# A language-model tower: another order for the gate chain, the turned FFN sum in its own bank

### What is the reference?

```python
# recurrence: S=2048 positions as 16 tiles of 128 sequences; 8 steps of a sequence lie in a tile
q = sum_norm(elu(q) + 1); k = sum_norm(elu(k) + 1); rk = softmax(rk)
W = W + (bt * (vt - W @ kt)) (x) kt          # first memory, gives z
q_rec = softmax(h)
R = R + (rbt * (rvt - R @ rkt)) (x) rkt      # second memory
h = zt + R @ q_rec                           # 8 steps, each needs the one before
x = x + out_W @ hs
# mixture of 16 experts, two chosen
f = layernorm(x)
top2 = top_k(f @ gate_w + gate_b); g = softmax(top2)
y = f + sum_e g_e * (relu(f @ w1[e] + b1[e]) @ w2[e] + b2[e])
out = x + layernorm(y)
```

### Which lines change?

VectorE's order becomes: tail with mix and dot woven in, back with delta, rk_prep, gates with rk_sum, two steps of elu, then init, r_dot and r_delta; the rest of elu goes into the recurrence. TensorE and ScalarE handle two of the four key pairs ahead of the gate logits and two behind the gates' transpose. The turned y goes to `y_ps` and has a semaphore of its own. Two more expert slots run ahead of the recurrence (10, with 7 inside).

```diff
-KEYS1 = [("oT", 0)] + [("kq", i) for i in range(6)]
-XF = [("xfT", 0), ("xfT", 1)]
-KEYS2 = [("kq", 6), ("kq", 7)]
-GT = [("gT", 0)]
+KEYS1 = [("oT", 0)] + [("kq", i) for i in range(4)]
+BACK2 = [("xfT", 0), ("xfT", 1), ("gT", 0)]
+KEYS2 = [("kq", i) for i in range(4, 8)]
-SLOTS_BESIDE = [1, 1, 2, 1, 2, 1, 1, 0]
+SLOTS_BESIDE = [1, 1, 1, 1, 1, 1, 1, 0]
-BACK_FIRST = 10
+ELU_AT = {2: 1, 6: 2}
...
 # VectorE, tail(t)
-                dve.wait_ge(vec_full, t * 3 + 3)
-                a.did(V.tensor_tensor(cen[:], vec_ps[:].rearrange("p (b d) -> p b d", b=ROWS), xf[:], ALU.add))
+                dve.wait_ge(y_back, t + 1)
+                a.did(V.tensor_tensor(cen[:], y_ps[:].rearrange("p (b d) -> p b d", b=ROWS), xf[:], ALU.add))
 # VectorE, iteration(t)
-                starting = init(t)
-                small = chain(mix(t), dot(t), delta(t), islice(starting, 1), rk_sum(t), starting, r_dot(t), r_delta(t))
                 keys = iter(() if last else elu(t + 1))
+                changes = delta(t)
                 if first:
+                    run(chain(mix(t), dot(t), changes))
+                    run(rk_prep(t))
                     run(islice(keys, 2))
+                    run(rk_sum(t))
+                else:
+                    mixing = chain(mix(t), dot(t))
+                    if not second:
+                        weave(tail(t - 2), mixing, 1)
+                    run(mixing)
+                    weave(back(t - 1), changes, 1)
+                    run(changes)
                     run(rk_prep(t))
-                else:
-                    if not second:
-                        run(tail(t - 2))
-                    before = back(t - 1)
-                    weave(islice(before, BACK_FIRST), small, 1)
-                    next(keys, None)
-                    weave(before, small, 1)
-                    next(keys, None)
-                    run(rk_prep(t))
-                    weave(gates(t - 1), small, 1)
-                run(small)
-                run(keys)
+                    summing = rk_sum(t)
+                    weave(gates(t - 1), summing, 1)
+                    run(summing)
+                    run(islice(keys, 2))
+                run(chain(init(t), r_dot(t), r_delta(t)))
...
-                for _ in halves[0]:
+                for k, _ in enumerate(halves[0]):
                     next(halves[1], None)
+                    for _ in range(ELU_AT.get(k, 0)):
+                        next(keys, None)
                     next(after, None)
                 run(halves[1])
+                run(keys)
                 run(after)
...
 # TensorE, h_turned(t): ahead of writing vec_ps
-                    pe.wait_ge(v_did["tail"], (t - 1) * STEPS["tail"] + 1)
+                    pe.wait_ge(v_did["gates"], (t - 1) * STEPS["gates"] + 1)
 # TensorE, gate_logits(t): between the transposes of xf and the logits
-                if not last:
-                    keys(t + 2, 3)
 # TensorE, experts, first slot: ahead of writing y_ps
-                        wait(pe, y_copied, t)
+                        if not is_first(t):
+                            pe.wait_ge(v_did["tail"], (t - 1) * STEPS["tail"] + 1)
 # TensorE, y_turned(t)
-                pe.wait_ge(v_did["gates"], t * STEPS["gates"] + 1)
-                    mm = T_.transpose(vec_ps[:, q * P:(q + 1) * P], ysb[:, q * P:(q + 1) * P], ident[:])
-                mm.then_inc(vec_full, 1)
+                    mm = T_.transpose(y_ps[:, q * P:(q + 1) * P], ysb[:, q * P:(q + 1) * P], ident[:])
+                mm.then_inc(y_back, 1)
 # TensorE, iteration(t); ScalarE's iteration is reordered alike
-                    for p in range(3):
+                    for p in range(2):
                         keys(t + 1, p)
                 if not first:
-                    gate_logits(t - 1, last)
+                    gate_logits(t - 1)
+                if not last:
+                    for p in range(2, 4):
+                        keys(t + 1, p)
+                if not first:
                     experts(t - 1, 0, FFN_BEFORE)
-                else:
-                    keys(t + 1, 3)
                 recurrence(t, last)
```

More of the change, by code:

```diff
@@ L91, in ring_order @@
 def ring_order(back, own, ahead):
-    return BACK1 * back + OWN * own + KEYS1 * ahead + XF * back + KEYS2 * ahead + GT * back + AHEAD * ahead
+    return BACK1 * back + OWN * own + KEYS1 * ahead + BACK2 * back + KEYS2 * ahead + AHEAD * ahead
 FULL = ring_order(True, True, True)
@@ L349, in build @@
         y_copied = sem("y_copied")
+        y_back = sem("y_back")
         z_summed = [sem(f"z_summed{i}") for i in range(2)]
@@ L877, in back @@
                 a = stage("back", t)
-                dve.wait_ge(vec_full, t * 3 + 1)
+                dve.wait_ge(vec_full, t * 2 + 1)
                 a.did(V.tensor_tensor(hb[:], of_tile(t), vec_ps[:].rearrange("p (b d) -> p b d", b=ROWS), ALU.add))
@@ L889, in gates @@
                 rk_bc = rank[:].unsqueeze(1).broadcast_to([P, ROWS, E])
-                dve.wait_ge(vec_full, t * 3 + 2)
+                dve.wait_ge(vec_full, t * 2 + 2)
                 a.did(V.tensor_copy(lg[:, 0], vec_ps[:, 0:ROWS * E].rearrange("p (b e) -> p b e", b=ROWS)))
@@ L1192, in h_turned, with gate_logits @@
                 mm.then_inc(vec_full, 1)
-            def gate_logits(t, last):
+            def gate_logits(t):
                 done(pe, "back", t + 1)
@@ L1318, in _ @@
             h_turned(NT - 1)
-            gate_logits(NT - 1, True)
+            gate_logits(NT - 1)
             experts(NT - 1)
@@ L1489, in iteration @@
                 rk_exps(t)
-                if not last:
-                    keys_taken(t + 1, 3)
                 if not first:
                     gates_taken(t - 1)
+                if not last:
+                    for p in range(2, 4):
+                        keys_taken(t + 1, p)
+                if not first:
                     experts(t - 1, 0, FFN_BEFORE)
```

### What does the profiler show before the change?

One profiled execution on the slowest core, in us unless ns is written; L12 is line 12 of the kernel. 1 busy time (PEld: TensorE's weight loads), 2 busy tenths in 40 slices (PEclk: granted clock), 3 DMA queues, 4 the chain that ended last, 5 costly groups with the idle time before them and its releaser, 6 DMA issues.

```text
span 3225.6 us, 42670 instructions
## 1 busy us (share of the span) xinstructions
PE 2024.7 (63%) x13746; PEld 1273.2 (39%) x13746; DVE 2261.6 (70%) x5152; ACT 899.6 (28%) x1920; POOL 363.4 (11%) x261
## 2 busy tenths in 40 slices
PE   2864648576574748567474847657483865748475
PEld 1442534334251624435252534426152442526151
DVE  1563976877777686776777787776787677777782
ACT  0343223233232223232232323222232322223112
POOL 0000002020202002020201102020100202020112
PEclk9875669788786859687685878777695867768697
DMA  2000001020201001020201102020100102010102
GB/s 64 1 0 14 8 21 45 9 57 15 55 17 52 19 21 39 12 57 15 53 18 28 33 14 54 14 55 16 46 24 16 44 13 55 16 49 21 44 13 60
DMA packets 101067, 97.36 MB, mean 30 GB/s; under 512 B 38878, under 2 KB 67839, under 8 KB 100609
## 3 DMA queue, kind: packets, MB, share of 16 engines
q1 hardware_dynamic: 100834, 94.33, 11.4%
HBM read 80.64 MB, written 13.63 MB: 29 GB/s over the span
## 4 chain that ended last, share of the span: by engine, by line
PE 40%; issue 21%; DVE 17%; ACT 10%; DMA 5%; POOL 5%; SPq 3%; ACTq 0%; DVEq 0%; POOLq 0%
PE h_ps L1220 15%; POOL gx L487 5%; DMA gb<-g_rows 4%; PE ring_ps L1091 4%; PE ring_ps L1123 4%; PE l_pair L1258 3%; PE vec_ps L1190 2%; PE y_ps L1271 2%; PE l_pair L1154 2%; SPq L383 2%; ACT hT L1470 2%; DVE rdots L759 2%; DVE prod L839 2%; ACT kqT L1415 1%; ACT exT L1427 1%
## 5 line engine op out<-in xcount | busy, mean ns | idle before, releaser
L487 POOL TENSOR_TENSOR gx<-xT,gb 128x512 f32<-128x512 f32 x256 | 362.7, 1419 | 2842.5 <-DMA gb<-g_rows 2113.0
L819 DVE TENSOR_TENSOR zprod<-dots,u 128x128 f32<-128x128 f32 (+7 forms) x256 | 199.3, 800 | 365.8 <-PE h_ps L1220 363.9
L1258 PE MATMUL l_pair<-gx,w 64*128 64x512 f32 x1024 | 321.2, 703 | 185.2 <-POOL gx L487 145.4
L1220 PE MATMUL h_ps<-zprod,ident 128*128 128x128 f32 x2304 | 363.3, 325 | 40.8 <-DVE zprod L819 40.5
L1220 PEld LDWEIGHTS h_ps<-zprod,ident 128*128 128x128 f32 x2304 | 338.3, 234 | 98.2 <-issue 48.8
L1470 ACT ACTIVATE hT<-l_pair 128x1024 f32<-128x1024 f32 x256 | 263.0, 1027 | 408.2 <-PE l_pair L1258 408.2
L1220 PE MATMUL h_ps<-prod,ident 128*128 128x128 f32 x2304 | 318.3, 299 | 74.4 <-DVE prod L858 74.4
L1220 PEld LDWEIGHTS h_ps<-prod,ident 128*128 128x128 f32 x2304 | 302.9, 213 | 83.7 <-DVE prod L858 83.7
L1091 PE MATMUL ring_ps<-slowT,oT 64*128 64x256 f32 (+1 forms) x768 | 208.3, 502 | 146.0 <-ACT exT L1429 113.6
L1271 PE MATMUL y_ps<-hT,w 128*64 128x512 f32 x1024 | 290.1, 646 | 0.1
L839 DVE TENSOR_TENSOR prod<-rk,eh 128x384 f32<-128x384 f32 (+6 forms) x224 | 257.8, 1191 | 15.6 <-ACT eh L1506 12.6
(11 more groups left out here) (194 smaller groups left out, 2966.4 us busy)
## 6 DMA issues: line engine op xcount, KB each, us to landing
gb<-g_rows SPq DMA_DIRECT2D x256, 256.0 KB, 3.9
gram_rows<-exT SPq DMA_DIRECT2D x512, 16.0 KB, 1.8
raw<-gram_rows SPq DMA_DIRECT2D x128, 64.0 KB, 2.3
out_h<-h_all SPq DMA_DIRECT2D x16, 256.0 KB, 3.8
kqT<-in_dft SPq DMA_DIRECT2D x1, 1536.0 KB
w<-in_L_ffn_w SPq DMA_DIRECT2D x3, 512.0 KB
g_rows<-gT SPq DMA_DIRECT2D x16, 64.0 KB, 1.5
prod<-in_phase SPq DMA_DIRECT2D x1, 873.0 KB
```

What stands on the lines that cost most here:

```text
L487: pool.tensor_tensor(gx[e % 2][:], xT[:], gb[slot][:, e % CHUNK, :], ALU.mult).then_inc(gx_ready, 1)
L819: a.did(V.tensor_tensor(zprod[:, hh, 0:m, :], dots[:, hh, 0:m, ROWS + i].unsqueeze(3).broadcast_to([P, HH, m, DH]), u[:, hh, 0:m, :], ALU. ...
L1220: mm = T_.matmul(h_ps[half][:, 0:HH * DH], ident[:], src[:, half * HH:(half + 1) * HH, j, :], start=(j == 0 and not last), stop=(j == m - ...
L1258: mm = T_.matmul(l1_ps[a], w1[rows, e, :], gx[e % 2][rows, :], start=True, stop=True)
```

### How long did it take before?

| | before |
|---|---|
| time, median of 3 runs | 3233.92 us (3203.94 to 3239.64) |
| the profiled execution: its time / its span | 3227.52 us / 3225.6 us |
| busy PE (matmul) / PEld | 2024.7 us (63%) / 1273.2 us (39%) |
| busy DVE | 2261.6 us (70%) |
| busy ACT / POOL | 899.6 us (28%) / 363.4 us (11%) |
| chain that ended last | PE 40%, issue 21%, DVE 17%, ACT 10%, DMA 5%, POOL 5% |

### What was expected?

Between recurrences a single chain across all engines was taken to bound the kernel, no engine being full. Per iteration 6 + 15 - 6 + 4 - 2 = 17 us, times 15 iterations 255 us: 2975 us, range 2890 to 3090.

### Did it help?

Change in run time: -7.9%.

The changed kernel takes 2974.68 us (median of 4 runs, 2959.61 to 2978.65), where the kernel before took 3233.18 us (4 runs). The ratio is 0.921, 95% interval 0.9155 to 0.9265. Its profiled execution took 2971.65 us with a span of 2969.9 us.

A forecast was written before the change was run, and what follows sets the result against it.

The forecast's parts named there:

- Logits earlier: Ahead of the gate logits: the third key pair and the fourth's matmuls go behind them, about 6 us saved per iteration.
- Shorter gates: In the gates, 25.3 us before: with only rk_sum beside them an estimated 10 us, so 15 us saved per iteration.
- From g to the recurrence, two more expert slots: Between g and the recurrence: two more slots at 3.0 us each cost 6 us per iteration.
- the late key pairs fit beside the gate DMA: Behind the gates: the two key pairs moved there fit beside the DMA; no time of their own in the sum.
- The dot products, forecast to be just hidden: Behind the gates: with init and r_delta about 26 us, just hidden beside DMA and experts (about 38 us); GpSimd may slow them.
- The recurrence: Inside the recurrence: about 4 us return for the two slots moved ahead, elu costs about 2 us.
- Elu: The elu work moved inside the recurrence costs about 2 us per iteration.
- The way to slower: Ahead of the recurrence: VectorE, slowed beside GpSimd, arrives last; 28 us against 21, 3340 us; chance of slower 0.03.

### Why was the prediction right?

The forecast was 2975 us and the median is 2974.68 us. That it was met to within a microsecond is luck, as the terms below show; also, 255 us off the median of 3233.92 us are 2979 us, not 2975. That the change gains, and that the gates give most of it, is not luck. The main cause, outright: VectorE ran the recurrence's starting values and long dot products between the steps of the gate chain, for which TensorE, GpSimd and the gate DMA were waiting, and then sat idle itself while the experts ran. Put behind the gates, they fill that idle time. With these alone woven back into the gates, the otherwise changed kernel took 3185.41 us, 1.1% faster than before instead of 7.9%; with these alone moved in the kernel before, it took 3082.8 us, 4.1% faster.

Step by step, means per tile from the traces:

- Logits earlier because only two key pairs stand ahead of them: forecast 6 us, measured 6.5 us (35.45 to 29.00). With the old key order put back, and with it the two elu steps that stood in back, the kernel took 3036.64 us, so this part is worth about 62 us in all, net of what VectorE gives back. About 1.1 of the 6.5 us is TensorE's clock. This stretch ran at a mean granted clock either of 0.52 to 0.61 or of 0.77 to 0.87, from one tile to another; at the lower it took 37.7 us before and 32.3 us in the changed kernel, at the higher 30.5 and 25.1 us. That is 5.4 us at either; but before 4 of the 13 stretches had the higher one, in the changed kernel 6.
- Shorter gates: forecast 15 us, by estimating 10 us for what was left; measured 16.4 us (24.87 to 8.43). It is the largest term.
- From g to the recurrence, two more expert slots: forecast 6 us later, measured 5.2 us (31.95 to 37.12). That the late key pairs fit beside the gate DMA held: GpSimd's first product came 7.8 us after the start of g on average, 7.9 us before.
- The dot products, forecast to be just hidden beside the gate DMA and the experts: nearly so. Where VectorE had waited 14.95 us for TensorE at the recurrence's start, now TensorE waits 1.86 us for VectorE's second product, 1.3 us on average. With the slots put back to 8 ahead, TensorE waited 1.80 us for VectorE already at the first.
- The recurrence: forecast 4 us shorter for the two slots that left it and 2 us longer for elu (the elementwise step of the next tile's keys) that came in, so 2 us shorter; measured 0.7 us longer (89.29 to 90.03). This is the step that was off. From the third of its eight steps on, where the two slots had stood, the recurrence is 3.9 us shorter (77.0 to 73.1), about as forecast; but its first two steps are 4.6 us longer: the third starts 12.3 us behind the first sum before and 17.0 us behind it in the changed kernel. Elu came out at more than 2 us: with the dot products woven back into the gates, where VectorE comes early and elu stays inside, the third step starts after 15.4 us, 3.0 us later than before. VectorE's late arrival had no price in the sum: with the dot products alone moved in the kernel before, where elu stays ahead, it starts after 15.7 us, 3.4 us later. What TensorE's lower clock in the recurrence (mean granted clock 0.874, before 0.905) adds to this was not separated. With the two slots put back inside, the recurrence took 6.0 us more (96.06).

The sum of the measured terms is 6.5 + 16.4 - 5.2 - 0.7 = 17.0 us (the copy of the logits gives 0.1 back), against 17 forecast. So the total came out closer than its terms, by luck: the gains from gates, logits and slots came out 2.7 us larger than forecast, the recurrence 2.7 us worse.

The way to slower named in the prediction was that VectorE, slowed beside GpSimd by half of the 26 us that it gives to init, the dot products and r_delta, arrives last. Its mechanism is there, at about a quarter of the size. VectorE's rows of the kernel before (busy us, mean ns of one, idle before):
```profile
L759 DVE TENSOR_REDUCE rdots<-hs 128x56 f32<-128x1792 f32 (+6 forms) x112 | 136.1, 1215 | 1.3
...
L795 DVE TENSOR_TENSOR hs<-rdots 128x48 f32<-128x48 f32 (+2 forms) x96 | 22.6, 236 | 5.6 <-DVE rdots L762 2.8
```
and of the changed kernel:
```profile
L755 DVE TENSOR_TENSOR hs<-rk 128x1792 f32<-128x1792 f32 (+6 forms) x112 | 153.1, 1367 | 4.9
L759 DVE TENSOR_REDUCE rdots<-hs 128x56 f32<-128x1792 f32 (+6 forms) x112 | 136.6, 1220 | 3.9
...
L795 DVE TENSOR_TENSOR hs<-rdots 128x48 f32<-128x48 f32 (+2 forms) x96 | 62.9, 655 | 5.6 <-DVE rdots L762 2.8
```
The products of the dot products (L755) rose from 136.7 to 153.1 us in the run, those of r_delta (L795) from 22.6 to 62.9 us: together 56.7 us over 16 tiles, 3.5 us per tile where 13 us would have been needed. The sums (L759) did not change. What a kernel without this contention would take was not tried.

The parts do not add up: undone one at a time, the dot products' place loses 6.8 points of the 7.9% (0.9894 less 0.921), the key order 2.1, the slots 1.9. Their sum, 10.8 points, is more than the gain, so the parts lean on each other. The traces suggest how, though no run shows it for every pair: behind the gates the dot products make VectorE last (TensorE waited 3.65 us with that part alone), and then two slots ahead of the recurrence cost less, since they fill part of that wait.

### What carries over to other kernels?

Weaving independent work between the steps of a latency chain is free only while nobody waits for the chain's end. Look for the pair of waits that mirror each other: here TensorE waited 388 us for VectorE's g and VectorE 364 us for TensorE's sums, a sign that work sits on the wrong side of a hand-over. After moving it, count again who arrives last: here VectorE became the last to arrive at the recurrence, and that set what the other parts of the change were worth.

### What did the runs show of the hardware?

VectorE was slowed beside GpSimd only in some operations. A product of 128x80 elements took 0.25 us while GpSimd stood idle and 1.36 us beside one of GpSimd's multiplications (1.27 us apiece), and the sum reductions kept their time. The timeline of the changed kernel:
```profile
1313.10 0.25 DVE L795 TENSOR_TENSOR hs<-rdots 128x80 f32<-128x80 f32 x1
...
1313.47 1.28 POOL L487 TENSOR_TENSOR gx<-xT,gb 128x512 f32<-128x512 f32 x1 [0.71 <-PE l_pair L1261]
...
1315.76 1.27 POOL L487 TENSOR_TENSOR gx<-xT,gb 128x512 f32<-128x512 f32 x1 [1.01 <-PE l_pair L1261]
1315.77 1.36 DVE L795 TENSOR_TENSOR hs<-rdots 128x80 f32<-128x80 f32 x1
```
The product that started 0.01 us behind GpSimd's waited about as long as GpSimd's took. The Trainium skill, "SBUF — State Buffer", section "Who interferes with whom", says that VectorE and GpSimd share a pair of ports under an exclusive lock, which a VectorE instruction with two SBUF inputs needs against a reading GpSimd instruction, while reductions never contend. The trace agrees: L795 and L755 have two inputs and grew, L759 has one and went from 1215 to 1220 ns. GpSimd was slowed too: its multiplications (L487) took 1335 ns in the mean with the dot products woven back into the gates and 1489 ns in the changed kernel.

With TensorE's granted clock the same stage moved by 7 us. Two stretches of the changed kernel from turned sum to logits (us; busy us and count of PE, PEld, DVE, ACT, POOL; granted clock; DMA share; GB/s):
```profile
1918.10:1950.40 32.30, 22.00 (x85) 14.97 (x85) 24.19 (x67) 10.04 (x20) 0.00 (x0) 0.58 0.01 2
2088.90:2114.20 25.30, 14.84 (x84) 10.20 (x84) 22.93 (x67) 10.06 (x19) 0.00 (x0) 0.86 0.01 2
```
The same matmuls, at 0.58 and at 0.86 of full speed on average (the clock has two levels, 1.2 and 2.4 GHz, so the means are mixtures), took 22.00 and 14.84 us. TensorE ran the end of a recurrence ahead of both. Six of the 13 periods of the changed kernel had this stretch at the higher clock (0.80 to 0.87), and four of the kernel before (0.77 to 0.83), whose stretch holds more key pairs. What decides it is not shown by these runs. It means that stages are to be compared at the same granted clock: the 6.5 us for the logits are 5.4 us of key order and about 1.1 us of clock.
